# Whole-row first loads, four weight units kept beside the ring, and one late adapter add in an eight-core MLP with adapters

## The diff under test

x is loaded by one DMA and all weights by whole pairs, the first three pairs without a wait. The warm-up has 60 matmuls for 18. Units 4 to 7 of layer 0 are split into the space of `act_both`, which is written only in layer 1, so eight units have a place of their own. Rows 4 to 6 write the banks `proj[1]` to `proj[3]`, row 7 `acc[3]`. The adapter's projection follows row 2, and all adapter adds of rows 0 to 4 follow row 4. ScalarE and VectorE split units 0 to 6 ahead of the first finished row; the others are split behind rows 1, 3, 4 and 7. In the loop over finished rows the split of x's row now comes ahead of a unit, where before a unit came between the row's two adds and its low part. GpSimd's clearing of buffers is parted in two.

```diff
-EARLY = 3
-X_PARTS = [(0, 1), (1, 3), (3, 5), (5, 8)]
-W_PARTS = [(0, 0, 2), (0, 2, 4), (0, 4, 6), (0, 6, 8), (1, 0, 4), (1, 4, 8), (2, 0, 8), (3, 0, 8)]
+SIDE = 4
+HALVES = [(0, 4), (4, 8)]
-FIRST_ADD = 2
-WARM_UP = 18
+FIRST_ADD = SIDE
+WARM_UP = 60
+UNITS_BEHIND = {1: (7,), 3: (8,), 4: (9,), 7: (10, 11)}
...
+        l0_bank = acc + [proj[1], proj[2], proj[3], acc[3]]
...
+        spare = act_both.rearrange("p f s n -> p (f s n)")
+
+        def split_home(u):
+
+            if SIDE <= u < KH:
+                at = (u - SIDE) * 2 * UNIT
+                return spare[:, at:at + UNIT], spare[:, at + UNIT:at + 2 * UNIT]
+            r = ring_index(u) % RING
+            return whi[:, r, :], wlo[:, r, :]
...
-            for n, (u, a, b) in enumerate(W_PARTS):
-                c = slice(a * P, b * P)
-                sp.dma_start(raw_unit(u)[:, c], weights[u // 2][:, u % 2 * UNIT + a * P:u % 2 * UNIT + b * P]
-                             ).then_inc(first_in[n], 16)
-                if n == 0:
-                    load_x(0)
-                if n + 1 < len(X_PARTS):
-                    load_x(n + 1)
...
-            for q in range(EARLY, N_LOADS):
+            sp.dma_start(res[:], x).then_inc(x_in, 16)
+            for q in range(N_LOADS):
                 s = q % RAWS
                 if q >= RAWS:
                     sp.wait_ge(split_done, split_count(2 * (q - RAWS) + 1))
...
+            act.wait_ge(x_in, 16)
+            for a, b in HALVES:
+                rounded(xhi[:, a:b, :], res[:, a:b, :]).then_inc(x_hi, 1)
+            for n in range(len(HALVES)):
                 first_hi(n)
...
+            unit_hi(1)
+            unit_hi(2)
+            a0_hi()
+            unit_hi(3)
             b0_hi()
+            unit_hi(4)
             round_rows(t0, T_0)
+            unit_hi(5)
+            unit_hi(SIDE + 2)
             for m in range(KH):
-                if m < KH - 1:
-                    unit_hi(m + RING)
+                x1_round(m)
+                for u in UNITS_BEHIND.get(m, ()):
+                    unit_hi(u)
                 if m == 3:
                     agu_hi()
-                x1_round(m)
-            unit_hi(KH - 1 + RING)
...
             for m in range(KH):
                 x1(m)
-                if m < KH - 1:
-                    unit_lo(m + RING)
+                x1_low(m)
+                for u in UNITS_BEHIND.get(m, ()):
+                    unit_lo(u)
                 if m == 3:
                     agu_lo()
-                x1_low(m)
-            unit_lo(KH - 1 + RING)
...
             for m in range(KH):
-                if m >= 4:
-                    pe.wait_ge(x1_done, m - 3)
-                if m >= RING:
+                if m:
                     unit_ready(m)
+                if m == KH - 1:
+                    pe.wait_ge(x1_done, SIDE)
                 for k in range(KH):
...
-                if m == 1:
+                if m == FIRST_ADD - 2:
                     pe.wait_ge(factor_done, F_A0)
...
             pe.wait_ge(factor_done, F_AGU)
+            pe.wait_ge(x1_done, SIDE + 1)
             for k in range(KH):
                 pe.wait_ge(x1_split, k + 1)
```

More of the change, by code:

```diff
@@ L56 @@
 OUT_ORDER = [0, 4, 1, 5, 2, 3, 6, 7]
-assert W_PARTS[-1][0] + 1 <= RING
+assert SIDE == RING
 T_0, T_GU, T_D, T_UV = range(1, 5)
 def split_count(u):
[L65 to L72, removed]
+    return len(HALVES) + u
 def ring_index(u):
@@ L98 @@
 N_ZEROED = 8
-FIRST_ADD = 2
-WARM_UP = 18
+A_B_ZEROED = 2
+FIRST_ADD = SIDE
+WARM_UP = 60
 WARM_BASE, WARM_STEP = 99, 365
 WIDE = range(KH - 1)
+UNITS_BEHIND = {1: (7,), 3: (8,), 4: (9,), 7: (10, 11)}
 HIDDEN_LAG = 2
@@ L181, in adapted_layers @@
         bias_mask_in = sem("bias_mask_in")
-        x_in = [sem(f"x_in{k}") for k in range(len(X_PARTS))]
-        first_in = [sem(f"first_in{n}") for n in range(len(W_PARTS) + 2)]
+        x_in = sem("x_in")
         raw_in = [sem(f"raw_in{s}") for s in range(RAWS)]
@@ L259, in raw_unit @@
             return raw[:, (u // 2) % RAWS, (u % 2) * UNIT:(u % 2 + 1) * UNIT]
+        spare = act_both.rearrange("p f s n -> p (f s n)")
[5 more added lines that the diff above has]
+            return whi[:, r, :], wlo[:, r, :]
         @block.sync
         def _(sp):
-            def load_x(n):
-                k = slice(*X_PARTS[n])
-                sp.dma_start(res[:, k, :], x[:, k, :]).then_inc(x_in[n], 16)
-            for n, (u, a, b) in enumerate(W_PARTS):
-                c = slice(a * P, b * P)
-                sp.dma_start(raw_unit(u)[:, c], weights[u // 2][:, u % 2 * UNIT + a * P:u % 2 * UNIT + b * P]
-                             ).then_inc(first_in[n], 16)
-                if n == 0:
-                    load_x(0)
-                if n + 1 < len(X_PARTS):
-                    load_x(n + 1)
[L276 to L279, removed]
-            for q in range(EARLY, N_LOADS):
+            sp.dma_start(res[:], x).then_inc(x_in, 16)
+            for q in range(N_LOADS):
                 s = q % RAWS
@@ L318, in _ @@
                                allow_small_or_imprecise_dtypes=True).then_inc(warm_made, 1)
-            pool.dma_start(ids_rule_sb[:], ids_rule).then_inc(ids_in, 16)
             pool.dma_start(bias_mask_sb[:], bias_mask).then_inc(bias_mask_in, 16)
@@ L324, in _ @@
                 nc.gpsimd.memset(bgu_rule[:, 1, n:n + 1], n).then_inc(bgu_ruled, 1)
-            for t in (a_first[:, :, GRP:P], b_first[:], r_gate[:], r_up[:], bgu_f[:, FULL * P:NF * P], fold_rows[:],
-                      fold_low[:], ad_f[:, :, 0:GRP]):
+            for t in (a_first[:, :, GRP:P], b_first[:]):
                 nc.gpsimd.memset(t.bitcast(F32), 0.0).then_inc(zeroed, 1)
-            pool.wait_ge(zeroed, 3)
-            nc.gpsimd.affine_select(unit_matrix[:], r_gate[:, 0:P].bitcast(F32), [[-1, P]], ALU.not_equal,
-                                    1.0, base=0, channel_multiplier=1).then_inc(unit_made, 1)
             pool.wait_ge(rows_known, 1)
@@ L333, in _ @@
             gather(G_B0, b_raw[0:GRP], b0)
+            for t in (r_gate[:], r_up[:], bgu_f[:, FULL * P:NF * P], fold_rows[:], fold_low[:], ad_f[:, :, 0:GRP]):
+                nc.gpsimd.memset(t.bitcast(F32), 0.0).then_inc(zeroed, 1)
+            pool.wait_ge(zeroed, A_B_ZEROED + 1)
+            nc.gpsimd.affine_select(unit_matrix[:], r_gate[:, 0:P].bitcast(F32), [[-1, P]], ALU.not_equal,
+                                    1.0, base=0, channel_multiplier=1).then_inc(unit_made, 1)
+            pool.wait_ge(split_done, split_count(1))
             gather(G_AGU, agu_raw[:], agu)
-            pool.wait_ge(split_done, split_count(4))
+            pool.wait_ge(split_done, split_count(6))
             pool.wait_ge(rows_known, 2)
@@ L367, in b0_hi @@
             def b0_hi():
-                act.wait_ge(zeroed, N_ZEROED)
+                act.wait_ge(zeroed, A_B_ZEROED)
                 act.wait_ge(gathered[G_B0], 16)
@@ L425, in unit_hi @@
                 s, q = (u // 2) % RAWS, u // 2
[L426 to L429, removed]
+                act.wait_ge(raw_in[s], 16 * (q // RAWS + 1))
                 if u == U_DT:
@@ L432, in unit_hi @@
                 else:
[L433 to L436, removed]
+                    if u >= KH:
+                        act.wait_ge(unit_used, ring_index(u) - RING + 1 if u >= KH + RING else u - KH + 1)
+                    dst, _ = split_home(u)
                 rounded(dst, raw_unit(u)).then_inc(hi_done, 1)
             def first_hi(n):
[L440 to L443, removed]
+                c = slice(HALVES[n][0] * P, HALVES[n][1] * P)
+                act.wait_ge(raw_in[0], 16)
+                rounded(whi[:, 0, c], raw_unit(0)[:, c]).then_inc(hi_done, 1)
             def round_rows(t, n, rows=slice(0, P)):
@@ L494, in hidden_hi @@
                     rounded(tail_rows[0:TAIL, :], hidden[0:TAIL, f % 2, :]).then_inc(act_hi, 1)
+            act.dma_start(ids_rule_sb[:], ids_rule).then_inc(ids_in, 16)
             act.wait_ge(warm_set, 1)
             nc.scalar.activation(warm[:], warm[:], ACT.Silu)
[L499 to L504, removed]
-                first_hi(n)
[L506 to L511, removed]
+            act.wait_ge(x_in, 16)
+            for a, b in HALVES:
+                rounded(xhi[:, a:b, :], res[:, a:b, :]).then_inc(x_hi, 1)
+            for n in range(len(HALVES)):
+                first_hi(n)
+            unit_hi(1)
+            unit_hi(2)
+            a0_hi()
+            unit_hi(3)
             b0_hi()
+            unit_hi(4)
             round_rows(t0, T_0)
+            unit_hi(5)
+            unit_hi(SIDE + 2)
             for m in range(KH):
-                if m < KH - 1:
-                    unit_hi(m + RING)
+                x1_round(m)
+                for u in UNITS_BEHIND.get(m, ()):
+                    unit_hi(u)
                 if m == 3:
                     agu_hi()
-                x1_round(m)
-            unit_hi(KH - 1 + RING)
+            act.wait_ge(zeroed, N_ZEROED)
             bgu_hi(0)
@@ L635, in unit_lo @@
```

(69 more changed lines are left out.)

## What the kernel has to compute

```
x: (8, 256, 1024); all in float32
x = x + (x @ W.T + b) + 2.0 * ((x @ A0[id]) @ B0[id])                # layer 0, 1024 -> 1024, rank 16
gate = x @ Wg.T + 0.5 * ((x @ Ag.T) @ Bg.T)                          # layer 1, 1024 -> 2752
up   = x @ Wu.T + 0.5 * ((x @ Au.T) @ Bu.T)
act  = silu(gate) * up
x = x + act @ Wd.T + 0.5 * ((act @ Ad.T) @ Bd.T)                     # 2752 -> 1024
x = x + (x @ B2[id].T) @ A2[id].T                                    # layer 2, rank 16
x = x + (x @ B3[id].T) @ A3[id].T                                    # layer 3, rank 16
```

## The kernel as it stood

| | us |
|---|---|
| median of three runs | 246.67 |
| lowest, highest | 245.24, 246.78 |
| profiled execution: span of the slowest core (core 2) | 245.4 |
| profiled execution: span of the fastest core (core 5) | 240.8 |
| TensorE busy in that span | 232.3 (95%) |
| VectorE busy | 160.3 (65%) |
| ScalarE busy | 130.1 (53%) |

### Profiler output for the unedited kernel

One profiled execution on the slowest core, in us unless ns is written; L12 is line 12 of the kernel. 1 busy time (PEld: TensorE's weight loads), 2 busy tenths in 40 slices (PEclk: granted clock), 3 DMA queues, 4 the chain that ended last, 5 costly groups with the idle time before them and its releaser, 6 DMA issues.

```text
span 245.4 us, 3500 instructions; the slowest of 8 cores (240.8 to 245.4 us)
## 1 busy us (share of the span) xinstructions
PE 232.3 (95%) x1358; PEld 204.8 (83%) x1358; DVE 160.3 (65%) x251; ACT 130.1 (53%) x216; POOL 19.3 (8%) x35
## 2 busy tenths in 40 slices
PE   7389799999999999999999999999999999999990
PEld 7178689888888888888888888888988888888990
DVE  1535899679866687657888666866856565565221
ACT  3453565368755567545777547755744443333011
POOL 8500110004310100000200000000000000000000
PEclk9758999999999999999999999999999999999996
DMA  6998588637997576654598554555584657600005
GB/s 132 197 282 290 206 221 245 191 119 205 297 285 273 175 227 183 178 175 135 172 261 266 186 178 123 182 174 176 191 211 159 191 164 208 203 9 0 0 3 171
DMA packets 8912, 44.43 MB, mean 181 GB/s; under 512 B 1120, under 2 KB 2288, under 8 KB 4672
## 3 DMA queue, kind: packets, MB, share of 16 engines
q1 hardware_dynamic: 7632, 40.11, 55.1%
q0 software_dynamic: 1120, 3.84, 6.3%
q10 hardware_dynamic: 144, 0.26, 0.3%
HBM read 43.16 MB, written 1.05 MB: 180 GB/s over the span
## 4 chain that ended last, share of the span: by engine, by line
PE 87%; DMA 6%; SPq 3%; DVE 1%; ACT 1%; issue 0%
PE acc L798 82%; DMA raw<-in_weights 6%; PE proj L798 4%; SPq L270 2%; SPq L266 1%; DVE b_first L570 1%; ACT whi L357 0%; DVE wlo L561 0%; ACT rows_hi L357 0%; ACT res L551 0%; DVE r L653 0%; DVE r_uv L653 0%; DVE rows_sum L649 0%
## 5 line engine op out<-in xcount | busy, mean ns | idle before, releaser
L798 PE MATMUL acc<-x_both,whi 128*128 128x512 f32 (+1 forms) x424 | 148.3, 392 | 4.7 <-DVE x_both L561 4.1
L798 PE MATMUL acc<-x_both,wlo 128*128 128x256 f32 x408 | 115.8, 284 | 0.0
L561 DVE TENSOR_TENSOR wlo<-raw,whi 128x1024 fp32r<-128x1024 f32 (+2 forms) x76 | 88.6, 1167 | 33.2 <-ACT whi L357 33.2
L798 PEld LDWEIGHTS acc<-x_both,whi 128*128 128x128 f32 x424 | 80.0, 191 | 21.0 <-issue 5.2
L357 ACT ACTIVATE whi<-raw 128x1024 fp32r<-128x1024 f32 (+2 forms) x76 | 76.5, 1007 | 21.7 <-PE acc L798 13.4
L798 PEld LDWEIGHTS acc<-x_both,wlo 128*128 128x128 f32 x408 | 78.7, 193 | 1.3
L798 PE MATMUL acc<-act_both,whi 128*128 128x512 f32 (+1 forms) x189 | 59.6, 370 | 0.0
L798 PE MATMUL acc<-act_both,wlo 128*128 128x256 f32 x168 | 47.0, 280 | 0.0
L798 PEld LDWEIGHTS acc<-act_both,whi 128*128 128x128 f32 x189 | 34.1, 188 | 5.8
L798 PEld LDWEIGHTS acc<-act_both,wlo 128*128 128x128 f32 x168 | 31.7, 189 | 0.1
L357 ACT ACTIVATE x_both<-res 128x256 fp32r<-128x256 f32 (+2 forms) x20 | 9.2, 461 | 35.6 <-DVE res L676 16.7
(11 more groups left out here) (116 smaller groups left out, 140.0 us busy)
## 6 DMA issues: line engine op xcount, KB each, us to landing
raw<-in_weights SPq DMA_DIRECT2D x33, 1024.0 KB, 6.0
raw<-in_weights SPq DMA_DIRECT2D x4, 512.0 KB, 11.4
raw<-in_weights SPq DMA_DIRECT2D x4, 128.0 KB, 4.6
res<-in_x SPq DMA_DIRECT2D x2, 256.0 KB, 4.7
raw<-in_weights SPq DMA_DIRECT2D x2, 256.0 KB, 9.2
raw<-in_last_weights SPq DMA_DIRECT2D x1, 512.0 KB, 3.7
out_y<-res SPq DMA_DIRECT2D x4, 128.0 KB, 2.4
res<-in_x SPq DMA_DIRECT2D x1, 384.0 KB, 6.8
```

Source lines behind the costliest of these rows:

```text
L561: return nc.vector.tensor_tensor(dst, src, hi.bitcast(F32), ALU.subtract)
L798: return pe.matmul(dst, stationary, moving, start=start, stop=stop)
```

## On the chip

The kernel now needs 3.3% more time.

| | before | after |
|---|---|---|
| median of four runs, us | 246.34 | 254.91 |
| median of the runs that the ratio uses, us | 246.34 | 254.44 |
| profiled execution: time, us | not given | 254.44 |
| profiled execution: span of the slowest core (core 2 in both), us | 245.4 | 252.6 |
| median span of the eight cores, us | 244.0 | 250.9 |

The ratio of after to before is 1.0333, with a 95% interval of 1.0297 to 1.0369: slower by 3.3%.

What follows compares the result with a forecast made beforehand. Loads and splits bound the start, TensorE everything from the first gate add: row 0 finished at about 27 us, then 22 and 3 us, put that add at about 52.4 us, 0.8 later; predicted 247.5 us, 244.6 to 250.8 in 8 of 10 cases.

Steps and rivals of the forecast that it cites:

- near the same: Whole kernel: time within 1% of before, chance 0.44, against 0.24 for faster by over 1% and 0.32 for slower.
- the late adds: Layer 0's adapter adds: they give away TensorE's lead of two rows, so row 0 is finished no earlier than 26.72 us.
- the slower chain behind them: Finished rows queue on VectorE and ScalarE: a row with its unit takes about 3.5 us, against 2.3 before.
- TensorE is the limit from the gate's first add on: From the first gate add, at 51.6 us before, TensorE limits; the change leaves that stage alone, so this add moves the time.
- Row 0 at about 11 us: Kernel start: x and first pair, 2 MB, at nearly 327 GB/s, plus half a unit's split, put row 0 at about 11 us.
- If the clock holds: Layer 0 from row 0: with the clock held, five rows, the projection and the adds take 16 us.
- its way to slower: TensorE's waits for row 3's sum, unit 9 and gate add halve the clock; first gate and up tiles lose 3 us: 250.5.
- The first finished row at about 27 us: Layer 0: row 0 is finished at about 27 us, no earlier than the 26.72 us of before.
- 22 us for rows and units and 3 for the gate's adapter rows: Behind the first finished row: 22 us for eight rows and units 7 to 11, then 3 for the gate's adapter rows.
- 1.8 and 3.5 forecast: VectorE and ScalarE behind the first finished row: 1.8 us per row, about 3.5 us for a unit with its row.
- the 52.4 that it names: Gate's first adapter add: it comes at about 52.4 us, 0.8 later than before.
- TensorE's forecast waits: Before the gate's first adapter add, TensorE waits for row 3's sum, for unit 9 and for this add.

## Looking back

### Why the prediction was wrong

The forecast was 247.5 us, between 244.6 and 250.8, with "near the same" as the likeliest outcome. The time went from 246.34 to 254.91 us (254.44 as the median of the runs that the ratio uses), by a ratio of 1.0333 (1.0297 to 1.0369). The forecast had the late adds and the slower chain behind them in its sum; what it had wrong lies ahead of them, in the start of row 0 and in the clock.

**The main cause of the loss.** The change puts the adapter's projection behind row 2 and its adds behind row 4, where they stood behind rows 1 and 2, so layer 0's finished rows start late; it then passes them through a serial chain on VectorE and ScalarE that eats all of TensorE's lead. The first finished row came at 31.6 us instead of 25.5 (medians of the cores), and from there to the gate's first adapter add it was 25.5 us against 24.9, although TensorE had by then done two more rows. With projection and adds put back behind rows 1 and 2 the changed kernel took 249.98 us; with the unit splits put back ahead of a row's low part it took 249.59; with both 247.41, 0.34% above the kernel before (0.05 to 0.62%). That is 7.0 of the 8.1 us.

Of the 6.1 us by which the first finished row came later, 3.6 went with projection and adds put back. The other 2.5 are mostly not the late row 0: the adds then began at 25.6 us, only 0.4 later than before, but VectorE had units 5 and 6 to split first and took up the row 2.0 to 2.6 us after the adds began, against 0.3 to 0.4 in the kernel before. Projection and adds were moved only together. In the changed kernel VectorE waited 1.0 to 1.1 us for row 4's sum, and before that 0.7 to 5.5 us for the projection, behind which its order puts units 5 and 6. So the adds alone would have brought about 1 us, an estimate from the first of these waits.

**That TensorE is the limit from the gate's first add on, so that the time moves by what happens to this add: right.** From it to the end of the span were 193.7 us before, 193.5 after, and 193.1 to 193.7 in all six edits (medians).

**Row 0 at about 11 us: wrong by 1.8 to 3.8 us.** This is the first step that failed. The sum let 2 MB come at nearly 327 GB/s. On the slowest core the DMA engines moved 153, 269 and 320 GB/s in the three stretches of 4 us up to 12 us, part of it for the two pairs behind, and x and the first pair were there only at 13.3 us. In the kernel before the first two stretches had 104 and 224 GB/s, so its profile already showed a slow start. With each pair asked for only when the one before had landed, row 0 started 0.9 us earlier, and the time was 254.06 us, since the next pair was then late. So of the 2.7 us by which row 0 was late in the median, sharing explains 0.9; the other 1.8 remain with only 2 MB on the way, and it is mainly the rate before the first landing that was misjudged.

The Trainium skill, page "DMA: Bandwidth & Descriptors", section "Queues, rings and completion order", says that each engine takes the descriptors of a ring in order, though a later one may finish its write first; by that rule later loads of the same queue hold up an earlier one little, and the 0.9 us fit it.

**"If the clock holds": it did not.** TensorE idled 3.39 us between warm-up and row 0 on the slowest core, and the granted clock was then 0.50, the lower of its two levels (1.2 of 2.4 GHz), from 16 to 20 us. Row 0 began at 14.78 us and the first finished row came 19.0 us later, where the one core whose clock held took 16.3. The forecast had the halved clock as its way to slower, but behind row 4 and with 3 us for the first gate and up tiles. It came before or within row 0, on seven of the eight cores. On the slowest core it came behind row 4 too (0.57 from 48 to 52 us), and there it cost little: the stretch from the first finished row to the gate's add was 25.5 to 25.9 us on all cores. The clock is not the whole loss either: on the core whose clock held, the gate's add came at 54.9 us, 4.5 later than the median before, and the kernel before also ran at about 0.50 from 12 to 16 us on seven cores. No run changed the clock alone in the changed kernel.

The Trainium skill, page "TensorE: Matmul & The Clock Gate", section "What's actually happening", says that the throttled state is the default and that activity releases it. The traces fit that: stretches of 1 us on the slowest core hold 6 or 7 warm-up matmuls up to 7 us and 10 or 11 from there to 11 us, and with 85 warm-up matmuls instead of 60 the clock stayed at 1.00 on all cores from 12 to 24 us.

**The first finished row at about 27 us: wrong, 29.4 to 33.8 us.** It is the sum of the two steps above: five rows, the projection and the adds took 16.3 us on the core whose clock held, as forecast with 16, but started later and ran slower elsewhere. In the changed order a late row 0 passes on in full, since the finished rows wait for five rows behind it; with projection and adds put back, row 0 was as late (13.6 us), but the adds began only 0.4 us later than in the kernel before.

**From there 22 us for rows and units and 3 for the gate's adapter rows: right in sum.** It was 25.5 to 25.9 us on all cores, on the slowest 22.2 for rows and units (33.77 to 55.94 us) and 3.7 for the rest; a row alone took 1.78 us and a row with a unit behind it 3.51, against 1.8 and 3.5 forecast. (The forecast's own terms, 27 and 22 and 3, give 52.0 us for the gate's add and not the 52.4 that it names.) Two of TensorE's forecast waits were there on the slowest core: 1.81 us for row 3's sum and 1.79 us for unit 9. The third, for the gate's add, was 0.9 us on five cores and absent on three (the slowest is one), where TensorE, its clock down again behind row 4, came last itself. So the mechanism behind the first row was read rightly from the profile of before, and the start was mis-sized: 52.4 us were forecast for the gate add, 57.2 is the median and 59.6 the slowest core.

**What the change itself bought.** Units 4 to 7 beside the ring and rows 4 to 6 in the projection's banks let TensorE run two rows ahead, 5.9 us of work (34.05 to 39.9 us on the slowest core). Nothing behind it used them: there TensorE worked 4.1 of the 8 us from 40 to 48 us. With both orders put back, and 85 warm-up matmuls, the kernel took 246.64 us, a ratio of 1.0010 (0.9969 to 1.0052): then what is left of the change neither costs nor brings anything that can be measured. How much of the last 0.8 us is the clock is not settled, as the two kernels' intervals overlap.

### What to carry to other kernels

Before an engine is given more to run ahead on, find the point from which its work is limited again, and follow what the other engines must do between its first finished result and that point; results held back to be finished together start that chain later and give the lead away. In such a chain, put long independent work between the two halves of a handover, not behind it: the same unit cost 2.3 us with its row in one order and 3.5 in the other. Gains of edits to one chain need not add up, as each shortens it only until the next engine is the limit: here 4.5 and 4.9 us gave 7.0 together.

### What the runs showed of the hardware

The length of one idle stretch did not decide whether TensorE's clock fell: in the changed kernel it fell after 1.88 us of idle time on core 5, and held after 2.54 us on core 7, at like times. TensorE's first matmuls of row 0 (timelines of core 5, then core 7):

```profile
12.75 0.72 PE L784 MATMUL acc<-x_both,whi 128*128 128x512 f32 x1 [1.88 <-DVE wlo L546]
...
13.48 0.63 PE L784 MATMUL acc<-x_both,whi 128*128 128x512 f32 x1
```
```profile
13.15 0.47 PE L784 MATMUL acc<-x_both,whi 128*128 128x512 f32 x1 [2.54 <-DVE wlo L546]
...
13.57 0.40 PE L784 MATMUL acc<-x_both,whi 128*128 128x512 f32 x1
```

A 512-column matmul took 0.63 us on the one and 0.40 on the other; the granted clock from 14 to 16 us was 0.50 and 1.00.

The clock column of the first microseconds is to be read with care. In the kernel before it shows 1.00 from 4 to 8 us, yet row 0's first 512-column matmul took 0.63 us there, the length that goes with 0.50 above:

```profile
5.43 0.63 PE L798 MATMUL acc<-x_both,whi 128*128 128x512 f32 x1
```

A load asked for only after the one before has landed is dear: with the pairs loaded one after the other the rounding of the second 1 MB pair began 5.0 to 7.2 us after that of the first on the eight cores, against 2.8 to 3.5 in the changed kernel.
